# One block in place of third attention, fourth norm and transformer, and the rotary sums on GpSimd

## What was changed

Third norm, third attention, fourth norm and transformer become one block, `transformer(k, w, f)`, with one list. The list has new kinds of units: FW, FP, FT, FH, FL (weights and context), NS, NR, NX, NT (third norm, two tiles of one sequence at a time), QK, QH, QL (queries), MS (scores), MM and MB (maximum), EX (exponential), MT and MC (transposition and copy), MV (values), RD (denominator), MOC, MY, MX (result to `x`), LS, LR, LX, LK (fourth norm). A tile of the third attention is the l-th of its sequence: T = 2i + l.

The values product is written the other way round: it gives features by tokens with a row for the sum of weights, so that the transposition L1484 and DVE's scaling L1553 go, and the denominator is taken in at MX by a factor that RD multiplies with the gate. Of the four copies of a tile, DVE makes the first and the last, ACT the two between (before, they took turns). MS uses all four score banks, MT, MV and MY the four `work` banks that P and T use too. Z is done by GpSimd instead of DVE.

```diff
-def stage_three(k, f):
...
-        layer_norm(k, "ln3", before=f.first_columns, beside=f.folded_queries)
...
+    1.MC.1 0.LX.0 1.MT.2 1.EX.3 1.MM.1 0.A.0 1.MC.2 1.RD.0 1.MS.2 0.AH.0 1.MT.3 0.AL.0 1.MS.3 1.MC.3 0.P.0 1.MM.2 1.MV.0 1.MM.3 0.Q.0 1.MB.0 1.EX.0
+    0.B.0 1.EX.1 0.N.0 1.EX.2 0.Z.0 1.MT.0 1.MOC.0 0.P.1 1.EX.3 1.MC.0 1.MT.1 1.RD.0 0.Q.1 1.MY.0 1.MT.2 1.MC.1 0.N.1 1.MC.2 0.B.1 0.K.0 1.MX.0 1.MT.3
...
+ENGINE4 = {"PE": ("FW", "FP", "FT", "NT", "QK", "MS", "MT", "MV", "MY", "A", "P", "T", "S", "PT", "SP", "V", "WO", "LH", "C2", "F", "F2"),
...
+           "POOL": ("FZ", "NR", "LR", "Z", "K", "RS")}
...
+COPIED_BY = "DAAD"
+NORMS_OF_X = ("NS", "LS")
...
+def transformer(k, w, f):
...
+                if what == "FZ":
...
+                    pool.memset(ctxT[i][j][DC:DA, 0:NK].bitcast(F32), (1.0, 0.0)[j]).then_inc(q.e["rows_zeroed"], 1)
...
+                elif what in ("NR", "LR"):
+                    n = 0 if what == "NR" else 1
+                    pool.wait_ge(q.e["var_done"], n + 1)
+                    pool.tensor_tensor(q.rstd[:], q.var[:], w.minus_half[:, 0:TB], ALU.pow).then_inc(q.e["rstd_done"], 1)
...
+                elif what == "Z":
+                    pool.wait_ge(*finished("B", j, l, q))
+                    pool.tensor_tensor(q.rotated[j], q.part_a[j % 2][:], q.part_b[j % 2][:], ALU.add).then_inc(q.e["rotated_done"], 1)
...
+                elif what == "MS":
+                    to = chunk(j)
+                    if T >= 1:
+                        pe.wait_ge(*before(T, 1, "EX", j))
...
+                elif what == "MV":
+                    for t in range(KT):
+                        m = keys_of(t)
+                        if t % 4 == 0:
+                            pe.wait_ge(*finished("MC", t // 4, l, q))
+                        mm = pe.matmul(to[0:DA, 0:P], f.ctx_rows[i][0:m, t, :], a.probsT[T % 2][0:m, t, :], start=(t == 0), stop=(t == KT - 1))
+                elif what == "MY":
+                    pe.wait_ge(*finished("MOC", 0, l, q))
+                    mm = pe.matmul(to[:, 0:D], a.oT[T % 2][:], f.wv[:], start=True, stop=True)
...
+                elif what == "MOC":
+                    act.wait_ge(*full("MV", 0, l, q))
+                    act.copy(a.oT[T % 2][:], bank("MV", 0, l, q)[0:DA, 0:P]).then_inc(q.e["mo_done"], 1)
...
+                    dve.tensor_tensor(a.rgate[n][:], a.rden[n][:], k.gates[:, 1:2], ALU.mult).then_inc(q.e["rgate_done"], 1)
+                elif what == "MX":
+                    dve.wait_ge(q.e["rgate_done"], l + 1)
+                    dve.wait_ge(*full("MY", 0, l, q))
+                    dve.scalar_tensor_tensor(out=q.x[:, l, :], in0=bank("MY", 0, l, q)[:, 0:D], scalar=a.rgate[T % 2][:, 0:1], in1=q.x[:, l, :],
+                                             op0=ALU.mult, op1=ALU.add).then_inc(q.e["attended"], 1)
...
-                elif what == "Z":
-                    dve.wait_ge(*finished("B", j, l, q))
-                    dve.tensor_tensor(q.rotated[j], q.part_a[j % 2][:], q.part_b[j % 2][:], ALU.add).then_inc(q.e["rotated_done"], 1)
...
-def stage_four(k, w):
-    layer_norm(k, "ln4", in_place=True)
-    transformer(k, w)
...
-            stage_three(k, f)
-        stage_four(k, w)
+            transformer(k, w, f)
```

More of the change, by code:

```diff
@@ L1639, in filled_banks @@
             score[i].append((what, j, l))
-        elif what in ENGINE4["PE"]:
+        elif what in ENGINE4["PE"] and what != "MS":
             before = work[-4:-3]
@@ L1782, in __init__ @@
                 self.pT.append(sb("pT2", [P, H4, P]))
-                self.spread, self.oT = ([sb(f"{n}{t}", [P, HP, P]) for t in range(TB)] for n in ("spread", "oT"))
+                self.spread, self.oT = ([part[:].rearrange("p (c q) -> p c q", q=P) for part in parts] for parts in (self.part_b, self.part_a))
                 self.h_rows, self.xn = (self.k_unit[0][:, n * S:(n + 1) * S].rearrange("p (t d) -> p t d", d=D) for n in range(2))
@@ L1813, in full, with before, chunk, keys_out @@
         def full(what, j, l, q):
+            if what == "MS":
+                return q.e["ctx_score_full"], KCH * l + j + 1
             n = fills[what, j, l, q.i][0] + 1
             return (q.e["score_full"] if what == "S" else e["work_full"]), n
+        def before(T, back, what, j):
+            return finished(what, j, (T - back) % TB, seqs[(T - back) // TB])
+        def chunk(c):
+            return score[c // 2][:, c % 2 * BANK:c % 2 * BANK + even(c)]
+        def keys_out(eng, q, c, T):
+            copy = eng.copy if eng is nc.scalar else eng.tensor_copy
+            tiles, m = len(key_tiles(c)), keys_of(4 * c)
+            eng.wait_ge(*full("MT", c, T % TB, q))
+            if T >= 2:
+                eng.wait_ge(*before(T, 2, "MOC", 0))
+            copy(a.probsT[T % 2][0:m, 4 * c:4 * c + tiles, :],
+                 bank("MT", c, T % TB, q)[0:m, 0:tiles * P].rearrange("p (t q) -> p t q", q=P)).then_inc(finished("MC", c, T % TB, q)[0], 1)
+        def moments(dve, q, n, rows):
+            for t in range(TB):
+                dve.bn_stats(q.stats[:, t, :], rows(t)).then_inc(q.e["stats_done"], 1)
+            me, ve, mo, vo = (q.stats[:, :, c] for c in (1, 2, 4, 5))
+            dve.wait_ge(q.e["stats_done"], TB * (n + 1))
+            dve.tensor_tensor(q.half_sum[:], me, mo, ALU.add)
+            dve.tensor_tensor(q.spread_of[:], me, mo, ALU.subtract)
+            dve.tensor_tensor(q.half_var[:], ve, vo, ALU.add).then_inc(q.e["halves_done"], 1)
+            dve.wait_ge(q.e["halves_done"], n + 1)
+            dve.tensor_scalar(q.mean[:], q.half_sum[:], 0.5, None, ALU.mult)
+            dve.tensor_scalar(q.half_var[:], q.half_var[:], 1.0 / D, LN_EPS, ALU.mult, ALU.add)
+            dve.tensor_tensor(q.spread_of[:], q.spread_of[:], q.spread_of[:], ALU.mult).then_inc(q.e["moments_done"], 1)
+            dve.wait_ge(q.e["moments_done"], n + 1)
+            dve.scalar_tensor_tensor(out=q.var[:], in0=q.spread_of[:], scalar=0.25, in1=q.half_var[:], op0=ALU.mult,
+                                     op1=ALU.add).then_inc(q.e["var_done"], 1)
+        def normalise(dve, q, n, to, rows):
+            dve.wait_ge(q.e["rstd_done"], n + 1)
+            for t in range(TB):
+                ins = dve.tensor_scalar(to[:, t, :], rows[:, t, :], q.mean[:, t:t + 1], q.rstd[:, t:t + 1], ALU.subtract, ALU.mult)
+            return ins
         block = s.block()
```

510 lines of the change are left out of this document (213 added, 297 removed), and 3 rows, old and new, of the table ENGINE4.

## The program it belongs to

```python
x = x + jnp.tanh(g_xattn[0]) * _L0_xattn_ref(_layernorm(x, axis=-1), ctx_768, ...)
x = x + jnp.tanh(g_ffn[0]) * _L0_ffn_ref(_layernorm(x, axis=-1), ...)
x = x + jnp.tanh(g_xattn[1]) * _L1_xattn_ref(_layernorm(x, axis=-1), ctx_768, ...)
x = x + jnp.tanh(g_ffn[1]) * _L1_ffn_ref(_layernorm(x, axis=-1), ...)
```

## Where the time went without the edit

| what | value |
|---|---|
| median of 3 runs | 495.68 us (495.19 to 497.13) |
| the profiled execution | 496.39 us, slowest core's span 494.4 us |
| what lies around the span | 1.99 us |
| PE, DVE, ACT, POOL busy, share of the span | 87%, 64%, 54%, 23% |
| from the end of stage two (292.05 us) to the end | 202.35 us |

### Profiler output for the unedited kernel

The page is one execution under the profiler, slowest core; times in us unless marked ns, Lnnn a source line. Parts: engine busy times, 40 slices in busy tenths (PEclk is TensorE's granted clock), DMA queues, the critical chain, the costliest instruction groups (busy, mean ns, idle before and its releaser), DMA issues. The chain is left out here.

```text
span 494.4 us, 9012 instructions; the slowest of 8 cores (482.4 to 494.4 us)
## 1 busy us (share of the span) xinstructions
PE 427.9 (87%) x3395; PEld 294.0 (59%) x3395; DVE 316.9 (64%) x733; ACT 267.0 (54%) x508; POOL 115.0 (23%) x159
## 2 busy tenths in 40 slices
PE   8995999999799998977998975994668999779987
PEld 7443455554455553465887864893346787556775
DVE  4578367999699990056555655553695544985554
ACT  3561457788587779724435342451228844366833
POOL 4468526146123000032000023001243000261000
PEclk9997569999899999998999997897769999887999
DMA  3331513244232030028500000000000000000000
GB/s 95 94 73 30 106 44 79 67 106 92 54 66 56 14 116 3 1 48 204 150 1 1 1 0 2 1 1 1 1 0 1 1 2 1 1 0 1 1 2 21
DMA packets 20956, 19.03 MB, mean 38 GB/s; under 512 B 13199, under 2 KB 18376, under 8 KB 20914
## 3 DMA queue, kind: packets, MB, share of 16 engines
q1 hardware_dynamic: 17202, 12.06, 9.6%
q0 software_dynamic: 3712, 6.41, 6.3%
HBM read 11.84 MB, written 0.79 MB: 26 GB/s over the span
## 5 line engine op out<-in xcount | busy, mean ns | idle before, releaser
L915 DVE TENSOR_REDUCE a1m_maxima<-a1m_side 128x1 f32<-128x512 f32 (+1 forms) x208 | 126.2, 665 | 24.2 <-PE a1m_side L681 23.5
L857 ACT ACTIVATE a1m_probs<-a1m_score 128x1024 f32<-128x1024 f32 (+1 forms) x104 | 106.3, 1025 | 32.0 <-PE a1m_score L744 31.4
L681 PE MATMUL a1m_side<-a_k,a_q 64*128 64x512 f32 (+1 forms) x256 | 77.8, 431 | 4.0 <-DMA a_k<-a_k_lo 3.8
L744 PE MATMUL a1m_score<-a_q,a_k 64*128 64x256 f32 (+1 forms) x416 | 75.5, 316 | 0.0
L775 PE MATMUL a1m_o<-a1m_probs,a_v 128*9 128x256 f32 (+1 forms) x832 | 65.7, 388 | 2.8 <-ACT a1m_oT L864 1.3
L681 PEld LDWEIGHTS a1m_side<-a_k,a_q 64*128 64x128 f32 x256 | 39.9, 193 | 47.1 <-issue 22.7
L744 PEld LDWEIGHTS a1m_score<-a_q,a_k 64*128 64x128 f32 (+1 forms) x416 | 48.3, 188 | 8.0 <-issue 7.8
L1840 POOL TENSOR_TENSOR tr_inverse_s<-tr_norms_s,t_minus_half 128x16 f32<-128x16 f32 x8 | 24.7, 3095 | 42.2 <-DVE tr_norms_s L2048 42.2
L1991 ACT ACTIVATE arena<-tr_score,tr_bias_s,tr_inverse_s 128x128 f32<-128x128 f32 (+1 forms) x64 | 30.2, 501 | 1.5 <-DVE tr_bias_s L2063 1.5
L345 POOL DMA_DIRECT2D a_k<-a_k_hi x28 | 14.3, 519 | 66.0 <-ACT a1m_shift_rows L832 61.5
L1188 ACT ACTIVATE m_silu<-ln_h 128x512 f32<-128x512 f32 (+1 forms) x24 | 14.4, 598 | 23.3 <-PE ln_h L1158 23.3
(11 more groups left out here) (322 smaller groups left out, 918.9 us busy)
## 6 DMA issues: line engine op xcount, KB each, us to landing
arena<-in_L_ffn_W_dram POOLq DMA_DIRECT2D x16, 128.0 KB, 4.2
t_wqkv<-in_L_ffn_wqkv_dram SPq DMA_DIRECT2D x2, 768.0 KB
a_k<-a_k_hi SPq DMA_DIRECT2D x28, 50.0 KB
a_k<-a_k_hi POOLq DMA_DIRECT2D x28, 50.0 KB, 2.4
a_k<-a_k_lo POOLq DMA_DIRECT2D x28, 50.0 KB, 3.3
a_k<-a_k_lo SPq DMA_DIRECT2D x28, 50.0 KB
expert_w<-in_L_ffn_W_dram SPq DMA_DIRECT2D x1, 1364.0 KB, 7.0
a_ctx<-in_ctx_dram SPq DMA_DIRECT2D x2, 576.0 KB
```

The lines of the kernel that those rows point to most:

```text
L681: mm = pe.matmul(side[bank][:, j * width:(j + 1) * width], q4[b][rows, h0 // 2 + p, qt * P:(qt + 1) * P], k4[n % SLOTS][rows, p, at:at + w ...
L744: return pe.matmul(score_ps[step % 2][0:n, cols], k4[g % SLOTS][rows, p, t * P:t * P + n], q4[b][rows, h0 // 2 + p, :], start=True, stop=True)
L857: act.activation(probs[step % NPB][0:n, :], score_ps[step % 2][0:n, :], ACT.Exp, scale=float(HD1) ** -0.5).then_inc(probs_done, 1)
L915: dve.tensor_reduce(to, from_, X, ALU.max).then_inc(max_done, 1)
```

## Forecast, written ahead of the run

PE, busy 87% of the span, loses time where idle or at the lower clock; DVE is full in both layer heads. Gains 4.4 + 8.6 + 8.8 + 3.0 - 0.8 = 24.0 us took 496.39 to 472.4, median 471.7, said 472; range 462 to 485.

## Timing with the edit

Faster: a run takes 3.9% less time than it did.

The changed kernel took 478.13 us in the median of four runs (474.86, 476.62, 479.64 and 513.49); the kernel before took 496.4 beside it. The ratio is 0.9605, with a 95% interval of 0.9539 to 0.9671: 19.6 us less. The prediction was 472, between 462 and 485.

The account below looks back on a forecast made before the run.

Parts of the forecast that it names:

- 0.8 for small waits: In the first two tiles PE stands at MY for ACT's copy: 0.2 us a tile, 0.8 us lost.
- 9.0 of work that the new list places behind the first P: Layer 0's head: two values products, one tile's transpositions, A and two MY, 9.0 us of added PE work.
- 7.4 of work that now stands earlier: Sequence 0's later S, SP, PT and V, 7.4 us, placed in layer 0's head by the new list.
- The head of the block, 4.4: Third norm on two tiles instead of four, no block end: first scores at 299.0 instead of 303.45, 4.4 us earlier.
- The fourth norm, 8.6: Fourth norm and attention's end: 5.77 us without PE go, plus 0.8 of idle and 2.0 of low clock, 8.6 us.
- The head of layer 0, 8.8: First P to second sequence's BI: 28.4 us plus 16.4 of added work, 44.8, become 36, gaining 8.8 us.
- Z on GpSimd, 3.0: Rotary sums moved off DVE at 1.27 us each, bound 1.95: 3.0 us gained, between 0 and 8.
- The rival in which GpSimd ends layer 1: GpSimd's chain ends at 463, 6 us late; layer 1 loses 6 instead of winning 3: 481 us, chance 0.10.
- PE's idle time in five places: Behind stage two: third norm, attention's end, fourth norm with block ends, and the heads of layers 0 and 1.

Follow-up runs that it names:

- the serial list: Changed kernel with third attention, then both sequences' fourth norm, then layers in the old order, without overlap; part behind stage two 195.2 us, 8.0 less than before.
- z_split_b: Changed kernel with the keys' sums Z on VectorE and the queries' on GpSimd; part behind stage two 184.4 us, 146.2 from the first P.

## Review

### Why the prediction came out, step by step

By the marks, in medians over the cores, with the prediction's terms turned into the same four stretches:

```
stretch                            predicted  measured
to the first MS                     -4.4       -3.1
first MS to first P                -16.8      -17.8
first P to second BI.0, layer 0     +7.6      +10.3
from there to the end              -10.4      -14.0
sum                                -24.0      -24.6
```

(The second row is 8.6 for the fourth norm, less 0.8 for small waits, and 9.0 of work that the new list places behind the first P. The third is 36 less 28.4. The fourth is 3.0 for the sums and 7.4 of work that now stands earlier.) The sum is right within 1 us, but that is luck in part: the head of the block, the head of layer 0 and the sums on GpSimd all brought less than was said, and a gain of 6.6 us that no term stood for made up for them.

**The head of the block, 4.4.** It gave 3.1. The chain was added up rightly but for one link, NX at 0.55 us, which took 1.48 to 1.80 beside a memset. With the memsets moved, the first scores come 4.2 earlier than before, and 6.24 us behind the first instruction, where the prediction said 6.0.

**The fourth norm, 8.6.** Right. First P stands 30.3 us behind the first MS on core 3 and 20.9 earlier than before in the median; 30 and 21 were said. No gap of PE was over 3 us: the longest was 2.14, at the first MT. Without the overlap, first P comes only 7.6 earlier.

**The head of layer 0, 8.8.** It was sized too high. The prediction's stretch ended at 378.0, which lay 2 us ahead of the second sequence's BI.0 (380.0), so 46.8 us, not 44.8, were to become 36. They became 40.4 on core 3: 6.4 gained. The clock did what was hoped for on this core, 1.00 in place of 0.80. PE's idle time didn't: 3.8 and 4.0 us in the two rows from 332.30 to 372.74 together make 7.8, hardly under the 8.75 of before. PE is busy for 0.81 of this stretch, and I had taken 0.9. VectorE, at 31.75 of 40.4 us, did more than the 28 counted, part of it KM's stalls.

**Z on GpSimd, 3.0.** This is the step that failed. The kernels with and without it differ by 0.3 us from the first P to the end. I took 1.27 us as the price of a sum and held 1.95, "were the two engines to take turns at memory", as the upper bound. They do take turns: the bound was the mechanism, and it falls on the neighbour as well. The longest sum took 1.72 us and the longest KM 1.79. The Trainium skill, GPSIMD Engine Reference, Key points, says that GpSimd contends with VectorE instructions that have two inputs in SBUF; KM is one, and the trace agrees, with 0.68 turned into 1.76 us. The rival in which GpSimd ends layer 1 did not come about. Its last K of that layer began at 431.21 and ended 1.3 us ahead of the second BI.0 at 435.39, which followed the maximum of PE's scores; its chain was close, but the stretch was shorter than before.

**Where the missing gains came from.** The last stretch brought 14.0 us; 7.4 of it is work moved ahead. Of the other 6.6, the sums can have brought none, and with the serial list the stretch from the second BI.0 of layer 0 to the end takes 112.8 (114.2 before, 100.2 after). So it is the order again, now in the rest of layer 0 and the start of layer 1: from the second BI.0 of layer 1 to the end nothing is gained (38.0 us before, 37.6 after). The prediction left that stretch unchanged. It counted PE's idle time in five places and left out the 3.77 us of 378 to 418, and it put nothing for the clock there. The first sequence is 18 us ahead of the other on core 3 (3.6 before on core 1), and that its next work fills PE's idle time behind the other is my reading of these rows. These are the stretches of the kernel before, core 1, cut closer than in the earlier trace rows:

```profile
381.00:400.00 19.00, 19.00 (x184) 14.73 (x184) 9.73 (x20) 15.48 (x56) 0.00 (x0) 0.91 0.00 1
400.00:418.00 18.00, 16.06 (x159) 13.97 (x154) 8.68 (x33) 6.70 (x12) 1.39 (x2) 1.00 0.01 1
418.00:441.60 23.60, 19.50 (x96) 13.93 (x95) 19.47 (x42) 9.82 (x18) 9.07 (x3) 0.86 0.00 1
```

PE is idle for 6.0 us in them, and only one is at 1.00. In the rows of after, from 372.74 to 421.66, PE is idle for 4.4 and two of three rows are at 1.00. The rows don't hold the same work one by one, so how the 6.6 us divide between idle time and clock isn't shown.

**472 against 478.** The part's sum was right, so the miss is in what stands ahead of it. In the profiled executions the slowest core ended stage two at 292.05 before and at 293.59 after, and 1.5 of the 2.5 us between 472.4 and 474.86 are that; the other 1.0 is this core's part, 179.4 where 178.4 was said. The rest lies between executions: 476.62 is the median of the three runs that are compared, and 478.13 that of all four. The same program's cores reach the end of stage two 15 us apart, with different clocks granted in the first 100 us (0.81 and 0.74 in the first two stretches of 50 us on core 3, the last; 0.93 and 1.00 on core 6, the first), and the slowest of eight sets the time. The prediction had no term for that; its range held it.

### What to carry to other kernels

An operation moved to GpSimd is priced by what runs beside it. Where VectorE had a product of two SBUF operands, or a TENSOR_SCALAR from SBUF to SBUF, at that place, the two took turns here, and part of the time that was given away came back as stalls of the neighbour; operations that read PSUM, and reductions even from SBUF, kept their times, so GpSimd's work is better placed beside those, or where the neighbour waits for it anyway. A list that lets one sequence run ahead of the other was worth more than all the rest of the change, block ends included (16.6 against 8.0 us here), and part of that is the clock: with the gaps went stretches at 1.2 GHz, and PE was busy for 8.8 us less. When eight cores differ by more than the change is worth, measure the changed part on each core, from its own start, and look at the cores one by one before you give a difference of medians a cause: the 4.7 us of `z_split_b` were mostly clock, and the cores told them apart.
